# A four-layer graph network: the self term of layer 0 goes onto a copy of the diagonal blocks, and the order of some blocks changes

## The chip, the cores and the metric

The kernel runs on one core of a Trainium2 chip. All data is float32. The metric is the device time in microseconds (us) of one execution; the time before is the median of three runs. The engines are PE (matmul; its weight loads are listed as PEld), ACT, DVE, POOL (GpSimd) and SP, which only issues transfers here.

## The reference

Sixteen graphs of 512 nodes with 128 features go through four layers, each `x = layernorm(x + layer(x, adj))`. Cut to what matters here:

```python
# layer 0
agg = epsilon * x + einsum('bnm,bmd->bnd', adj, x)
h   = silu(rmsnorm(agg @ W1 + b1))              # 512 wide
out = h @ W2 + b2
# layer 1
d   = (sum(adj, -1) + 1e-5) ** -0.5             # scale of layer 1, from the rows of adj
out = d * (adj @ (d * (x @ W))) + b
# layer 2: a joint network on the first 25 nodes of each graph, five groups of joints
# layer 3
s_out, s_in = rsqrt(sum(adj, 1)), rsqrt(sum(adj, 2))       # 0 where the sum is 0
pre = xn @ W_self + (xn - s_out * (adj @ (s_in * xn))) @ W_neigh
out = softplus(pre)
```

## The kernel before

Graphs are handled in pairs: `body(t)` runs for t = 0 to 8. For t < 8 (`one` in the code) it does layer 0 of pair t, and for t > 0 (`two_`) the layers 1 to 3 of pair t-1, interleaved by hand in one list for each engine; engines meet only at semaphores. Softplus and the last norm of a pair come one body later still. `s` is the graph in the pair. The first pass (t = 0) has layer 0 alone, the last (t = 8) no layer 0.

For each graph PE transposes the adjacency in 16 blocks (`transpose_adjacency`, matmul at L480), ACT copies each row of four blocks to `adjT` (L863) and sums it. `neighbours0` (L502) is x times adjT: four matmuls of 512 columns into one PSUM bank. `self0` (L510) adds epsilon * x: POOL has put that product into `ex` (L1396), and PE transposes its four blocks on top of the same bank. ACT copies the bank to `aggT` (L872). `hidden` (L535) is four matmuls with W1 into three banks in turn; ACT adds the bias (L888) and squares (L890), in the first pass DVE adds the bias (L1137). The squares are added (`add_squares`: L1100, L1103 and L1108 on DVE, L1455 and L1506 on POOL), `sum_squares` (L546) sums over the partitions, DVE and POOL make the inverse root (L1093, L1362), `spread_rms` (L556) spreads it over the partitions, DVE multiplies (`normalise`, L1114), ACT applies SiLU (L935), `project0` (L569) multiplies by W2. DVE adds the residual `xb` = x + b2 (L1088; POOL makes `xb` at L1379, in the same memory as `ex`), takes the statistics, normalises to `x1` (L1294) and scales to `x1s` (L1299), with which `neighbours1` (L487) of the next body begins. POOL adds the bias of layer 1 in `x1b` (L1532).

The joint network is L718 (its first aggregation, from `x2`, L1046), `ygT` on ACT (L923), L739 (first weights, 20 matmuls of 50 columns in two halves, k = 0 and 1), the ReLU on DVE (`hg`, L1208), L762 and smaller steps. The product with vs of layer 3 is L626: 128x128 matmuls, each with a block of adjT as its own weights.

The scales from the degrees come from `scales()` on POOL: two additions into `pw`, two subtractions for zero sums, one power over 24 columns (L1362, output `scal`), one product. Eight of the columns are the scale of layer 1, 16 those of layer 3.

The order of POOL in a body t > 0: `ex` of both graphs, the variance chain of layer 1 (L1413 to L1419; in the last pass L1402 and L1404 for the joints alone come first), `xb(0)`, the degree of the joints, squares, scales of the final norm, inverse roots, the scales of layers 2 and 3, `xb(1)`, `scales()`, the scales of the joints, then the norm of layer 0 and `x1b`.

The loads are issued by SP at the start in one list: identity, two halves of graph 0's adjacency, x of graph 0, graph 1's adjacency, W1, epsilon, b1, x of graph 1, constants, weights.

Of the kernel before, what the change touches and what calls it, by code (L numbers as in the profile page):

```python
# [18 lines left out]
P = 128  # L19
# [45 lines left out]
def build(nc, x, adj, l0_eps, l0_w1, l0_b1, l0_rms, l0_w2, l0_b2, l1_w, l1_b, l2_w1, l2_b1, l2_w2,  # L65
# [8 lines left out]
    with ctx:  # L74
# [61 lines left out]
        ex = two("ex", [P, NB, D])  # L136
        xb = ex
# [56 lines left out]
        def flat4(tile):  # L194

            return tile[:, :, :, :].rearrange("p a s k -> p (a s k)")

# [107 lines left out]
        stat_sb = sem("stat_sb")  # L305
# [4 lines left out]
        ex_sb = sem("ex_sb")  # L310
# [55 lines left out]
        def _(sp):  # L366
# [28 lines left out]
            for half_in, at in ((adj_half_in, 0), (adj_in[0][0], NODES // 2)):  # L395
# [42 lines left out]
        def _(pe):  # L438
# [12 lines left out]
            def body(t, h, q, one, two_):  # L451
# [40 lines left out]
                def neighbours0(s, j):  # L492
# [5 lines left out]
                    if j == 0:  # L498
# [6 lines left out]
                def self0(s):  # L505
# [165 lines left out]
                if first:  # L671
# [34 lines left out]
                if one and not first:  # L706
                    self0(0)
                    for j in range(NB):
                        neighbours0(1, j)
                    self0(1)  # L710
# [32 lines left out]
                if one:  # L743
# [828 lines left out]
```

## Time and profile before

| | us |
|---|---|
| median of 3 runs | 505.07 (503.17 to 508.43) |
| the profiled execution, its own time | 504.54 |
| its span in the profile | 502.7 |
| busy in the span: PE, DVE, POOL, ACT | 469.6, 362.9, 274.8, 223.4 |
| granted PE clock, mean | 0.973 |

The profiled execution's time is its span and what lies around it, 1.84 us. A float32 matmul appears as two records of equal length ("x8" is four matmuls), a transpose as one. The chain of waits is followed back from the last instruction: each step is the work that released the next. A busy PE is a modelled time, since matmuls are pipelined; the distances in the chain are the better measure of what one costs. In windows, PEclk 1.00 is 2.4 GHz and 0.50 is 1.2 GHz, and a number between is a mean over the window.

### The profile page before, as it was taken

To read this page: it belongs to the slowest core of one execution; us is meant where nothing else is said; L and a number is where in the kernel's file an instruction comes from. 1 tells how busy PE (TensorE), PEld (TensorE's weight loads), DVE (VectorE), ACT (ScalarE), POOL (GpSimd) and SP (SyncE) were. 2 spreads that over 40 slices of the span, in tenths; PEclk is the share of its full clock that TensorE was granted. 3 is DMA by queue.
4 is the path that set the end of the run, shared out by engine and by line. 5 is a ranking of instruction groups with operands and counts; after the bars stand their busy time and mean duration, and the time that the engine had idled before them with its cause. 6 is when DMAs were issued, how large, how long until landed. Compare 5 with 4: busy or idle time off the path is not lost.

```text
span 502.7 us, 8215 instructions
## 1 busy us (share of the span) xinstructions
PE 469.6 (93%) x2888; PEld 358.0 (71%) x2888; DVE 362.9 (72%) x1199; ACT 223.4 (44%) x421; POOL 274.8 (55%) x392
## 2 busy tenths in 40 slices
PE   7877899999999999999999999999999999997891
PEld 4455559966689658986689657896489766895791
DVE  2677737885797668976597866976689766976566
ACT  3443375433852456334753447425663337513011
POOL 0364348743794367851795448842777427952522
PEclk9999999999999998999999998999999999999687
DMA  8650002400160001600042001600025001000002
GB/s 255 164 204 1 2 1 77 135 0 1 42 210 2 1 1 42 210 2 2 21 159 74 0 0 43 211 1 0 2 73 179 1 1 37 6 1 2 0 22 63
DMA packets 32751, 28.28 MB, mean 56 GB/s; under 512 B 4041, under 2 KB 24774, under 8 KB 32710
## 3 DMA queue, kind: packets, MB, share of 16 engines
q1 hardware_dynamic: 32710, 27.75, 17.1%
q8 instruction: 23, 0.38, 0.3%
q14 instruction: 18, 0.15, 0.1%
HBM read 23.55 MB, written 4.19 MB: 55 GB/s over the span
## 4 chain that ended last, share of the span: by engine, by line
PE 77%; DVE 15%; issue 3%; DMA 2%; POOL 1%; SPq 1%; ACT 0%; POOLq 0%; DVEq 0%
PE bank L626 11%; PE bank L535 11%; PE bank L502 10%; PE bank L487 9%; PE bank L569 6%; PE bank L480 5%; PE bank L762 4%; PE bank L519 3%; PE bank L638 3%; PE bank L546 3%; PE bank L739 3%; DVE hT L1114 3%; DVE x L1119 2%; PE bank L602 2%; DMA epsc<-L_gnn_epsilon 2%
## 5 line engine op out<-in xcount | busy, mean ns | idle before, releaser
L569 PE MATMUL bank<-w,hT 128*128 128x128 f32 x512 | 65.9, 277 | 3.4 <-ACT hT L935 3.3
L487 PE MATMUL bank<-adjT,x1s 128*128 128x512 f32 (+2 forms) x144 | 61.3, 547 | 3.1 <-DVE x1s L1299 3.1
L569 PEld LDWEIGHTS bank<-w,hT 128*128 128x128 f32 x512 | 60.9, 192 | 4.2 <-ACT hT L935 4.2
L535 PE MATMUL bank<-aggT,w 128*128 128x512 f32 x128 | 63.5, 620 | 0.2
L502 PE MATMUL bank<-adjT,xin 128*128 128x512 f32 x128 | 61.2, 594 | 1.1 <-DMA xin<-x 1.1
L626 PE MATMUL bank<-vs,adjT 128*128 128x128 f32 x512 | 61.5, 276 | 0.0
L935 ACT ACTIVATE hT<-hT,rmsc 128x512 f32<-128x512 f32 x64 | 42.9, 713 | 39.9 <-DVE hT L1114 39.8
L626 PEld LDWEIGHTS bank<-vs,adjT 128*128 128x128 f32 x512 | 59.5, 193 | 0.0
L863 ACT ACTIVATE adjT<-bank 128x512 f32<-128x512 f32 x64 | 37.9, 596 | 39.2 <-PE bank L480 39.2
L888 ACT ACTIVATE hT<-bank,b1c 128x512 f32<-128x512 f32 x56 | 40.5, 722 | 18.9 <-PE bank L535 18.9
L1413 POOL TENSOR_TENSOR vE<-mv,ln_eps 128x8 f32<-128x8 f32 (+1 forms) x8 | 3.8, 470 | 82.4 <-DVE mv L1038 82.4
L1532 POOL TENSOR_TENSOR x1b<-x,bl 128x512 f32<-128x512 f32 x16 | 27.9, 1743 | 35.8 <-DVE x L1294 35.8
L480 PEld LDWEIGHTS bank<-con,adjn_both 128*128 128x128 f32 x256 | 31.0, 141 | 22.9 <-issue 19.8
L1114 DVE TENSOR_TENSOR hT<-hT,bank 128x512 f32<-128x512 f32 x64 | 41.2, 675 | 4.1 <-PE bank L556 4.1
L1014 DVE TENSOR_REDUCE sums<-adjn_both 128x4 f32<-128x2048 f32 x16 | 35.9, 2278 | 8.5 <-DMA adjn_both<-adj 8.5
L890 ACT ACTIVATE sqT<-bank,b1c 128x512 f32<-128x512 f32 x56 | 40.7, 727 | 0.0
L1023 DVE SCALAR_TENSOR_TENSOR r<-bank,scal,x1b 128x128 f32<-128x128 f32 x64 | 18.2, 345 | 27.8 <-PE bank L519 27.8
L480 PE MATMUL bank<-con,adjn_both 128*128 128x128 f32 x256 | 37.9, 273 | 0.4 <-ACT adjT L863 0.4
L535 PEld LDWEIGHTS bank<-aggT,w 128*128 128x128 f32 x128 | 21.8, 194 | 22.8 <-ACT sqT L890 13.6
L1362 POOL TENSOR_TENSOR rs<-mv,half 128x4 f32<-128x4 f32 x32 | 35.0, 1092 | 2.5
L487 PEld LDWEIGHTS bank<-adjT,x1s 128*128 128x128 f32 x144 | 23.5, 191 | 16.1 <-issue 11.0
L878 ACT ACTIVATE vs<-pre 128x512 f32<-128x512 f32 x16 | 10.0, 629 | 53.9 <-DVE pre L1336 53.9
(146 smaller groups left out, 946.2 us busy)
## 6 DMA issues: line engine op xcount, KB each, us to landing
adjn_both<-adj SPq DMA_DIRECT2D x15, 1024.0 KB, 7.9
xin<-x SPq DMA_DIRECT2D x16, 256.0 KB, 7.6
out<-yout SPq DMA_DIRECT2D x16, 256.0 KB, 2.3
adjn_both<-adj SPq DMA_DIRECT2D x2, 512.0 KB, 4.1
gw<-L_gnn_W SPq DMA_DIRECT2D x1, 640.0 KB
gw<-L_gnn_W SPq DMA_DIRECT2D x5, 128.0 KB
w<-L_gnn_W SPq DMA_DIRECT2D x2, 256.0 KB, 6.1
con<-shape_constants SPq DMA_DIRECT2D x1, 268.5 KB, 8.1
```

The costliest lines, as they stand in the source:

```text
L480: last = tp(bank[j % 2][:, i * P:(i + 1) * P], adjn[s][:, i, j * P:(j + 1) * P], ident)
L487: last = mm(bank[3 + s][:, lo * P:hi * P], x1s[r][s][:, j, :], adjT[r][s][:, j, lo * P:hi * P], start=(j == 0), stop=(j == NB - 1))
L502: mm(bank[4 if s == 0 else 0][:, :], xin[q][s][:, j, :], adjT[q][s][:, j, :], start=(j == 0), stop=False)
L535: mm(hidden_bank(s, k)[:, :], w1[:, k * P:(k + 1) * P], aggT[s][:, :], start=True, stop=True).then_inc(hid_ps, 1)
L569: last = mm(b[:, i * P:(i + 1) * P], hT[s][:, k, i * P:(i + 1) * P], w2[:, k, :], start=(k == 0 and i == 0), stop=(k == HB - 1 and i == NB ...
L626: last = mm(bank[s][:, i * P:(i + 1) * P], adjT[r][s][:, j, i * P:(i + 1) * P], vs[s][:, j, :], start=(j == 1 and i == 0), stop=(j == 0 an ...
L863: A(adjT[q][s][:, j, :], bank[j % 2][:, :], ACT.Identity, accum_out=sums[q][:, 1, s, j:j + 1]).then_inc(adjT_sb, 1)
L888: A(hT[s][:, k, :], hidden_bank(s, k)[:, :], ACT.Identity, bias=b1c[:, k:k + 1]).then_inc(hid_sb, 1)
L890: A(sqT[s][:, k, :], hidden_bank(s, k)[:, :], ACT.Square, bias=b1c[:, k:k + 1]).then_inc(sq_sb, 1)
L935: A(hT[s][:, k, :], hT[s][:, k, :], ACT.Silu, scale=rmsc[:, k:k + 1]).then_inc(silu_sb, 1)
L1014: V.tensor_reduce(sums[q][:, 0, s, :], adjn[s][:, :, :], AX.X, ALU.add).then_inc(rowsum_sb, 1)
L1114: V.tensor_tensor(hT[s][:, k, :], hT[s][:, k, :], bank[1][:, :], ALU.mult).then_inc(norm_sb, 1)
```

## The change

- The product `ex` is dropped. POOL makes `epsI` = epsilon times identity once, and for each graph `adjD`: a copy of the four diagonal blocks of adjT with `epsI` added. `neighbours0` leaves the diagonal blocks out (one matmul or two for each block row, six in all), `diagonal0` does them with `adjD` as four matmuls of 128 columns in the place of `self0`. `xb` has memory of its own.
- In passes t > 0 `hidden(1, 2)` moves behind `sum_squares(0)`, between the two halves of L739 of the joint network.
- The first pass: x of graph 0 is loaded ahead of the second half of its adjacency and epsilon ahead of graph 1's adjacency; PE goes from `neighbours0(0)` to the transposes of graph 1, then `diagonal0(0)`, the first block of `neighbours0(1)` and `hidden(0)`; ACT copies graph 1's blocks ahead of `aggT(0)`; `hidden(1, 3)` goes ahead of `spread_rms(0)`, `spread_rms(1)` ahead of `project0(0, 3)`; the additions of graph 1's squares come earlier, one of them on POOL.
- `scales()` is split: `degree_sums` (8 columns, for layer 1) stays about where it was, `degree_sums3` (16 columns, for layer 3) goes to the start of POOL's next body.

```diff
+            def diagonal(tile):
+                a = tile[:, :, 0:P]
+                return bass.AP(a.tensor, a.offset, [a.ap[0], [NODES + P, NB], [1, P]])
...
+            half(adj_half_in, 0)
             sp.dma_start(xin[0][0][:, :, :], graph(x, 0)).then_inc(x_in[0][0], 16)
+            half(adj_in[0][0], NODES // 2)
...
+                sp.dma_start(epsc[:, :], row(l0_eps, 1)).then_inc(eps_in, 16)
                 sp.dma_start(adjn[1][:, :, :], graph(adj, 1)).then_inc(adj_in[0][1], 16)
                 sp.dma_start(w1[:, :], l0_w1).then_inc(w1_in, 16)
-                sp.dma_start(epsc[:, :], row(l0_eps, 1)).then_inc(eps_in, 16)
...
-                    mm(bank[4 if s == 0 else 0][:, :], xin[q][s][:, j, :], adjT[q][s][:, j, :],
-                       start=(j == 0), stop=False)
+                    for lo, hi in ((0, j * P), (j * P + P, NODES)):
+                        if lo < hi:
+                            mm(b[:, lo:hi], xin[q][s][:, j, :], adjT[q][s][:, j, lo:hi],
+                               start=(j == 0), stop=False)
...
-                    pe.wait_ge(ex_sb, a(s))
+                    pe.wait_ge(adjD_sb, a(s))
-                        last = mm(b[:, j * P:(j + 1) * P], ex[s][:, j, :], ident, start=False,
-                                  stop=(j == NB - 1), is_transpose=True)
+                        last = mm(b[:, j * P:(j + 1) * P], xin[q][s][:, j, :], adjD[s][:, j, :],
+                                  start=False, stop=(j == NB - 1))
...
                     for j in range(NB):
                         neighbours0(0, j)
-                    self0(0)
                     for j in range(NB):
                         transpose_adjacency(1, j)
+                    diagonal0(0)
+                    pe.wait_ge(adjT_sb, 2 * NB)
+                    neighbours0(1, 0)
                     for k in range(HB):
                         hidden(0, k)
                     degrees()
-                    pe.wait_ge(adjT_sb, 2 * NB)
-                    for j in range(NB):
+                    for j in range(1, NB):
                         neighbours0(1, j)
-                    self0(1)
+                    diagonal0(1)
                     sum_squares(0)
...
-                    hidden(1, 2)
+                    if first:
+                        hidden(1, 2)
...
                     if one and k == 1 and not first:
                         sum_squares(0)
+                        hidden(1, 2)
...
-                    if first:
-                        spread_rms(0)
-                        hidden(1, 3)
-                    else:
-                        hidden(1, 3)
-                        spread_rms(0)
+                    hidden(1, 3)
+                    spread_rms(0)
...
                     project0(0, 0)
+                    sum_squares(1)
                     project0(0, 1)
-                    sum_squares(1)
                     project0(0, 2)
+                    spread_rms(1)
                     project0(0, 3)
-                    spread_rms(1)
...
                 if t == 0:
+                    adjacency(1)
                     neighbours0(0)
-                    adjacency(1)
...
+                    if t:
+                        dve.wait_ge(stat3_sb, t)
                     V.tensor_scalar(flat4(zer), flat4(sums[q]), 0.0, None, ALU.is_equal).then_inc(sum0_sb, 1)
...
-                for s in range(2):
-                        pool.wait_ge(x_in[q][s], 16 * h + 16)
+                if two_:
+                    if t > 1:
+                        pool.wait_ge(tz_sb, 2 * u - 2)
+                    degree_sums3(u)
+                if one:
+                    for s in range(2):
+                        pool.wait_ge(adjT_sb, 4 * a(s))
                         if two_:
-                            pool.wait_ge(r0_sb, 2 * t - 1 + s)
-                        G.tensor_tensor(wide(ex[s][:, :, :]), wide(xin[q][s][:, :, :]),
-                                        epsc[:, 0:1].to_broadcast([P, NB * D]), ALU.mult).then_inc(ex_sb, 1)
+                            pool.wait_ge(agg_ps, 2 * t - 1 + s)
+                        G.tensor_tensor(adjD[s][:, :, :], diagonal(adjT[q][s]),
+                                        epsI[:, :].rearrange("p (o d) -> p o d", o=1).to_broadcast([P, NB, P]),
+                                        ALU.add).then_inc(adjD_sb, 1)
...
+                def degree_sums3(p):
+                    S = sums[p % 2]
+                    out3 = scal[p % 2][:, 1:3, :, :]
+                    G.tensor_tensor(pw[:, 1:3, :, :], S[:, :, :, :], zer[:, :, :, :], ALU.add).then_inc(stat3_step, 1)
...
+                    rsqrt(out3.rearrange("p a s k -> p (a s k)"), pw[:, 1:3, :, :].rearrange("p a s k -> p (a s k)"),
+                          16, stat3_step)
+                    pool.wait_ge(stat3_step, 4 * p + 4)
+                    G.tensor_tensor(out3, out3, zr[:, :, :, :], ALU.mult).then_inc(stat3_sb, 1)
```

## Rows read from the trace of the kernel before

**Rows 1.** The page's part 4, the chain that ended last, by engine.
```profile
PE 77%; DVE 15%; issue 3%; DMA 2%; POOL 1%; SPq 1%; ACT 0%; POOLq 0%; DVEq 0%
```

**Rows 2.** The chain of waits, 104 to 163 us: start, us, what.
```profile
104.89 3.44 PE bank L487 x8
...
120.49 0.44 PE bank L510 x4
...
120.93 3.44 PE bank L502 x8
...
130.92 1.13 PE bank L535 x2
...
132.04 1.05 PE bank L739 x10
...
152.73 2.68 PE bank L626 x24
...
162.32 0.86 PE bank L487 x2
```

**Rows 3.** The chain of waits in two later stretches: where the next pair begins, and the last pass.
```profile
221.00 3.44 PE bank L487 x8
...
461.59 2.60 PE bank L487 x8
```

**Rows 4.** The grouped lines: line engine operation xcount | busy us, mean ns.
```profile
L502 PEld LDWEIGHTS bank<-adjT,xin 128*128 128x128 f32 x128 | 21.4, 191 | 14.2 <-issue 12.9 <-ACT adjT L863 1.3
...
L1362 POOL TENSOR_TENSOR scal<-pw,half 128x24 f32<-128x24 f32 x8 | 33.4, 4175 | 0.0
...
L1415 POOL TENSOR_TENSOR rA<-vE,half 128x8 f32<-128x8 f32 x7 | 11.5, 1647 | 0.6
```

**Rows 5.** POOL's timeline, 104 to 163 us: start, us, instruction [idle before].
```profile
121.29 0.56 POOL L1413 TENSOR_TENSOR vE<-mv,ln_eps 128x8 f32<-128x8 f32 x1 [10.89 <-DVE mv L1038]
...
124.10 1.27 POOL L1379 TENSOR_TENSOR ex<-xin,b 128x512 f32<-128x512 f32 x1
```

**Rows 6.** ACT's timeline, 104 to 163 us.
```profile
119.67 0.60 ACT L863 ACTIVATE adjT<-bank 128x512 f32<-128x512 f32 x1 [0.61 <-PE bank L480]
...
130.70 0.43 ACT L923 ACTIVATE ygT<-bank 128x250 f32<-128x250 f32 x1
```

**Rows 7.** DVE's timeline, 104 to 163 us.
```profile
131.62 0.69 DVE L1108 TENSOR_TENSOR sqT<-sqT 128x512 f32<-128x512 f32 x1
```

**Rows 8.** Windows of 2 us: busy per engine, then granted clock.
```profile
98.00:100.00 2.00, 2.00 (x20) 2.00 (x19) 0.47 (x6) 1.86 (x3) 1.21 (x2) 1.00 0.00 0
...
194.00:196.00 2.00, 2.00 (x9) 1.45 (x8) 1.08 (x4) 1.20 (x2) 1.60 (x2) 0.54 0.24 71
...
308.00:310.00 2.00, 2.00 (x10) 1.48 (x10) 1.97 (x5) 0.14 (x1) 2.00 (x2) 0.62 0.50 154
```

**Rows 9.** The timeline of the first pass, 0 to 52 us.
```profile
12.14 2.29 DVE L1014 TENSOR_REDUCE sums<-adjn_both 128x4 f32<-128x2048 f32 x1 [3.44 <-DMA adjn_both<-adj]
...
14.25 0.65 PE L510 MATMUL bank<-con,ex 128*128 128x128 f32 x4 [1.12 <-POOL ex L1396]
...
17.24 3.60 PE L535 MATMUL bank<-aggT,w 128*128 128x512 f32 x8
...
25.84 2.84 PE L535 MATMUL bank<-aggT,w 128*128 128x512 f32 x6
...
38.40 0.60 PE L556 MATMUL bank<-con,rms 128*128 128x128 f32 x4
```

**Rows 10.** The chain of waits, first pass: the load of epsilon.
```profile
3.84 9.18 DMA epsc<-L_gnn_epsilon
```

**Rows 11.** The timeline of the last pass, 450 to 503 us.
```profile
454.51 1.77 POOL L1532 TENSOR_TENSOR x1b<-x,bl 128x512 f32<-128x512 f32 x1 [2.10 <-DVE x L1294]
...
458.53 0.20 POOL L1402 TENSOR_TENSOR vE<-mv,ln_eps 128x2 f32<-128x2 f32 x1 [2.25 <-DVE mv L1038]
...
460.21 0.71 PE L718 MATMUL bank<-ahatA,x 128*128 128x125 f32 x4 [0.17 <-DVE x L1046]
```

More of the change, by code:

```diff
@@ L134, in build @@
         scal = [sb(f"scal_{q}", [P, 3, 2, NB]) for q in range(2)]
-        ex = two("ex", [P, NB, D])
-        xb = ex
+        xb = two("xb", [P, NB, D])
+        adjD = two("adjD", [P, NB, P])
+        epsI = sb("epsI", [P, P])
         aggT = two("aggT", [P, NODES])
@@ L304, in build @@
         half_sb = sem("half_sb")
-        stat_sb = sem("stat_sb")
+        stat1_sb = sem("stat1_sb")
+        stat3_sb = sem("stat3_sb")
+        stat3_step = sem("stat3_step")
         rA_sb = sem("rA_sb")
@@ L309, in build @@
         rs3_sb = sem("rs3_sb")
-        ex_sb = sem("ex_sb")
+        epsI_sb = sem("epsI_sb")
+        adjD_sb = sem("adjD_sb")
         xb_sb = sem("xb_sb")
@@ L706, in body @@
                 if one and not first:
-                    self0(0)
+                    diagonal0(0)
                     for j in range(NB):
                         neighbours0(1, j)
-                    self0(1)
+                    diagonal0(1)
                     degrees()
@@ L937, in body @@
                 if t == 0:
-                    hidden(1, (0, 1))
-                    silu(0, (0,))
-                    hidden(1, (2,))
-                    silu(0, (1,))
-                    hidden(1, (3,))
-                    silu(0, (2, 3))
+                    hidden(1)
+                    silu(0)
                     silu(1, (0, 1))
@@ L1096, in add_squares @@
                 def add_squares(s):
-                    if t == 0:
-                        dve.wait_ge(sq_sb, 4 * s + 2)
+                    if t == 0 and s == 0:
+                        dve.wait_ge(sq_sb, 2)
                         V.tensor_tensor(sqT[s][:, 0, :], sqT[s][:, 0, :], sqT[s][:, 1, :], ALU.add).then_inc(sq01_sb, 1)
@@ L1194, in body @@
                 if t == 0:
-                    for k in range(HB - 1):
+                    for k in range(HB):
                         hidden_rows(1, k)
@@ L1217, in body @@
                         if t == 0 and k == 0:
-                            hidden_rows(1, HB - 1)
+                            add_squares(1)
                 if ending(t):
@@ L1226, in body @@
                     normalise(0, HB - 1)
-                    add_squares(1)
+                    if t:
+                        add_squares(1)
                     dve.wait_ge(ahA_ps, t + 1)
@@ L1381, in l0_input, with degree_sums @@
                                     ALU.add).then_inc(xb_sb, 1)
+                def degree_sums():
+                    pool.wait_ge(sum0_sb, t + 1)
+                    S = sums[q]
+                    G.tensor_tensor(pw[:, 0, :, :], S[:, 0, :, :], slots(deg_eps), ALU.add).then_inc(stat_step, 1)
+                    pool.wait_ge(stat_step, t + 1)
+                    rsqrt(scal[q][:, 0, :, :], pw[:, 0, :, :], 8, stat1_sb)
+                def degree_sums3(p):
+                    S = sums[p % 2]
+                    out3 = scal[p % 2][:, 1:3, :, :]
+                    G.tensor_tensor(pw[:, 1:3, :, :], S[:, :, :, :], zer[:, :, :, :], ALU.add).then_inc(stat3_step, 1)
+                    G.tensor_tensor(zr[:, 0, :, :], slots(unit), zer[:, 0, :, :], ALU.subtract).then_inc(stat3_step, 1)
+                    G.tensor_tensor(zr[:, 1, :, :], zer[:, 1, :, :], slots(unit), ALU.subtract).then_inc(stat3_step, 1)
+                    pool.wait_ge(stat3_step, 4 * p + 3)
+                    rsqrt(out3.rearrange("p a s k -> p (a s k)"), pw[:, 1:3, :, :].rearrange("p a s k -> p (a s k)"),
+                          16, stat3_step)
+                    pool.wait_ge(stat3_step, 4 * p + 4)
+                    G.tensor_tensor(out3, out3, zr[:, :, :, :], ALU.mult).then_inc(stat3_sb, 1)
                 def last_scale(p, s):
@@ L1419, in body @@
                     G.tensor_tensor(vB[b], tB[b], rA[b], ALU.mult).then_inc(l1_step, 1)
-                def scales():
-                    pool.wait_ge(sum0_sb, t + 1)
-                    if two_ and not (isinstance(t, int) and t == 1):
-                        pool.wait_ge(tz_sb, 2 * t - 2)
-                    S = sums[q]
-                    G.tensor_tensor(pw[:, 0, :, :], S[:, 0, :, :], slots(deg_eps), ALU.add).then_inc(stat_step, 1)
-                    G.tensor_tensor(pw[:, 1:3, :, :], S[:, :, :, :], zer[:, :, :, :], ALU.add).then_inc(stat_step, 1)
-                    pool.wait_ge(stat_step, 5 * t + 2)
-                    G.tensor_tensor(zr[:, 0, :, :], slots(unit), zer[:, 0, :, :], ALU.subtract).then_inc(stat_step, 1)
-                    G.tensor_tensor(zr[:, 1, :, :], zer[:, 1, :, :], slots(unit), ALU.subtract).then_inc(stat_step, 1)
-                    flat = scal[q][:, :, :, :].rearrange("p a s k -> p (a s k)")
-                    rsqrt(flat, pw[:, :, :, :].rearrange("p a s k -> p (a s k)"), 24, stat_step)
-                    pool.wait_ge(stat_step, 5 * t + 5)
-                    G.tensor_tensor(scal[q][:, 1:3, :, :], scal[q][:, 1:3, :, :], zr[:, :, :, :], ALU.mult).then_inc(stat_sb, 1)
                 if one:
@@ L1495, in body @@
                     if t == 0:
-                        scales()
                         l0_input(0)
+                        add_squares(1)
+                        degree_sums()
                     else:
@@ L1514, in body @@
                     if t:
-                        scales()
+                        degree_sums()
                 if two_:
```

14 lines of the change are left out of this document (10 added, 4 removed).

## The prediction

> **What bounds the kernel now.** I read the shares of the chain that ended last first, then the chain itself over one pair in the middle, then each engine's timeline beside it and the granted clock in windows, last the first and the last pass. PE carries 77% of the chain, DVE 15% [rows 1]. Between 104.89 and 162.32 us, one pair, the chain is nearly unbroken PE work: what PE does less of there is won, and what POOL, ACT and DVE do matters only where PE comes to wait for it. A pair takes 57.43 us (162.32 - 104.89) [rows 2], the next one 58.68 (221.00 - 162.32) [rows 3]. The reader is to see that the longer one contains a stretch at 194 us in which the granted clock is 0.54 [rows 8]; the shorter has no such stretch.
>
> **Part 1, the diagonal blocks (all 16 graphs).** Per graph PE now does four `neighbours0` matmuls of 512 columns (each recorded as two passes), 3.44 us for x8, that is 430 ns a pass, and four transposes of `ex`, 0.44 us [rows 2]: 3.88 us. Afterwards it does six off-diagonal pieces (384, 128+256, 256+128, 384 columns) and four diagonal ones of 128. The columns stay 2048. A pass of 128 columns takes 111.7 ns (2.68 / 24) [rows 2], one of 384 takes 325 (2.60 / 8) [rows 3]; 256 lies midway, 218. So 4 x 325 + 4 x 218 + 4 x 111.7 off the diagonal, 8 x 111.7 on it: 1.30 + 0.87 + 0.45 + 0.89 = 3.51 us. Gain 0.37 us a graph, 0.74 a pair, 5.2 us over the seven pairs after the first (the first is part 4).
> Bounds: each piece loads its weights anew, and a load lasts 191 ns [rows 4], more than a pass of 128 columns. Were loads not hidden, the twelve passes of 128 would cost 80 ns more each, 0.96 a graph, and the gain would be a loss of 0.59. The row against that is L626: its 24 passes each have weights of their own and still come every 111.7 ns [rows 2]. I take that.
> The Trainium skill, page "TensorE: Matmul & The Clock Gate", section "Back-to-back issue gap", says that in a stream of load and matmul the spacing is set by both, about 81 ns at 128 columns where an isolated one would take 56; this speaks against cutting 512 columns into short pieces. By that ratio a short pass would be about 160 ns, an estimate, and part 1 would lose, which is rival B at a lower price (506.9 us); L626's 111.7 ns disagrees.
>
> **Part 2, POOL.** The product `ex` goes; an addition over 128x512 comes, which waits for the transposed graph on ACT. Nearest rows: the addition of a bias, 1.27 us beside a quiet DVE [rows 5], 1.77 beside a busy one [rows 11]. Graph 0: its four blocks are ready by 113.3 us and `diagonal0(0)` is due near 119: hidden. Graph 1: the last block is written at 119.67 + 0.60 = 120.27 [rows 6], so `adjD` is ready by 121.6 to 122.1; PE first does three microseconds of off-diagonal pieces from 120.6 and needs it at 123.2: hidden with 1 us to spare. What queues behind it on POOL is the variance chain at 121.29 [rows 5], late by 0.3 to 0.8 us; its reader is DVE's `x2` after the degree work, which has 2 us, and PE's L718 after that. Zero, and 0.5 us a pair if that cover is gone.
> The scales: one power over 24 columns takes 4.175 us, over 8 columns 1.647 [rows 4], so 0.158 us a column, and 16 columns take about 2.9. The 8-column part stays in place; the 16-column part with four small additions, about 3.9 us together, goes to the next body's start, into an idle stretch of 10.89 us from 110.4 to 121.29 [rows 5], whose room the two additions also share. Zero in passes 1 to 7. DVE's new waits for it (`zer`, `l3_values`) come over 10 us later.
>
> **Part 3, order in passes 1 to 7.** `hidden(1,2)` moves behind `sum_squares(0)`. The old short wait ahead of it goes: 1.13 us for x2 at 130.92 where 0.86 is its work, 0.27 [rows 2]. Late next: L739 now starts behind `ygT`, ready at 130.70 + 0.43 = 131.13 [rows 6], with PE free at 130.89: 0.24 plus a signal. With 1.05 us of L739 [rows 2] PE is at 132.24, the sum of squares on DVE ready at 131.62 + 0.69 = 132.31 [rows 7]: 0.12. ReLU on `hg` then starts 0.1 later. Net +0.1 us a pair, +0.7 in all; bounds -2 (the 0.27 alone, seven times) and +5 (ACT gets `hidden(1,2)` about 1 us later and hides none of it in five passes).
>
> **Part 4, first pass.** `diagonal0(0)` needs epsilon; it landed 9.18 us after its issue [rows 10] and held PE 1.12 us at 14.25 [rows 9]. It is now issued ahead of graph 1's matrix, and PE goes on to graph 1's transposes instead. These are late next: that matrix is there at 12.14 [rows 9], 0.45 later with one more issue ahead. Sixteen transposes with ACT's copies take 2.8 us: 15.4. Then ACT's `aggT(0)` 0.6, beside PE's first piece for graph 1: `hidden(0,0)` at 16.1 instead of 17.24 [rows 9], 1.15 gained. Until `hidden(1,0)`, formerly 25.84 [rows 9], PE has 0.65 (piece moved ahead) + 0.37 (part 1) less: 23.7, 2.15 gained. Then `add_squares(1)` no longer stands behind four multiplications on DVE: its first addition, 0.69 as a like one [rows 7], goes to POOL, the rest right behind the first multiplication, so the sum is there before PE wants it; and `spread_rms(1)` goes ahead of `project0(0,3)`, which is 8 passes x 111.7 ns = 0.89. That adds 1.58: `spread_rms(1)` at 34.7 against 38.40 [rows 9]. Gain 3.7 us; the multiplications of graph 1, its projection and its norm hang on it, in their old order to the pass's end. Bounds: 1.1 (only the wait on epsilon) to 5 (also the two additions, 1.4, off DVE's path).
>
> **Part 5, last pass.** Here POOL has no idle stretch. It ends `x1b` at 454.51 + 1.77 = 456.28 and takes up the variance of the joints at 458.53 [rows 11]. The moved 16-column part now stands between: 456.28 + 3.9 = 460.2, so the joints' variance starts 1.65 us late. Behind it hang DVE's `x2` and PE's L718 at 460.21 [rows 11], with everything behind it in PE's order. +1.65 us; bounds 0 and +4 (the pause also costs two stretches of low clock, at the price of part 6).
>
> **Part 6, the clock.** In two of the seven pairs the windows show the clock between its two levels, 0.54 and 0.62 as a mean over 2 us [rows 8]: it fell from 2.4 to 1.2 GHz for some 3 us, after L739 and L546; price 1.25 us each (58.68 - 57.43). `hidden(1,2)` now stands inside that stretch. I count one gone, -1.2; bounds -2.5 (both) and +6.2 (all seven pairs get it).
>
> **Sum.** -5.2 + 0.7 - 3.7 + 1.65 - 1.2 = -7.75 us. The profiled execution took 504.54 us (span 502.7 and 1.84 around it), so 496.8; the median of the runs is 505.07, 0.5 above: **497.3 us**, 1.5% faster. About 1%, 5 us, is what a measurement of this kernel can tell from no change.
>
> **Rivals.**
> A, small gain: the first pass wins only the wait on epsilon (-1.1 instead of -3.7) because DVE, not PE, paces its second half. For it: `spread_rms(1)` at 38.40 comes 12.6 us after `hidden(1,0)` [rows 9], far more than PE's work between them. Against: DVE's own work comes earlier too. -7.75 + 2.6 + 1.2 (no clock stretch saved) = -3.95: 501.1 us. Chance 0.20.
> B, slower: weight loads bind in the short pieces. Place: `neighbours0` and `diagonal0` of all graphs. If a pass of 128 took 191 ns, 16 x 12 = 192 passes x 80 ns = 15.4 us, so 512.7 us. The rest of the sum is used up at 7.75 / 192 = 40 ns more, so from 152 ns a pass on it is slower than before. Against it stands L626; for it only that the loads here are 191 ns. Chance 0.04.
> C, the clock: the new short waits of part 3 make PE fall to 1.2 GHz in all seven pairs: 497.3 + 1.2 + 6.2 = 504.7 us, no change. For it: one stretch at 0.54. Against: windows of 128-column matmuls stand at 1.00 [rows 8]. Chance 0.08.
> D, larger gain: both clock stretches go and the last pass hides the moved power: 497.3 - 1.2 - 1.65 = 494.4 us. It lies in the forecast's range. Chance 0.13.
> That the change does not do what it says is only possible in part 2, and would show as a wait of PE at `diagonal0`: within C's size.
> The Trainium skill, page "GPSIMD Engine Reference", section "Key points", says that GpSimd contends with VectorE instructions of two SBUF inputs; the trace has both ends, 1.27 and 1.77 us for a like addition, and by the slower the spare time above is 1 us still.
>
> **How the numbers follow.** Forecast 0.55, A 0.20, B 0.04, C 0.08, D 0.13. The range reaches from D less a microsecond to A plus one: 492.5 to 502.0. Faster by over 1% (below 500.0): forecast and D and a third of A, 0.74; same 0.20; slower 0.06.
>
> **What would show it.** L510 gone; six and four pieces for each graph in about 3.5 us; passes of 128 columns at 112 ns. PE never waits on POOL at `diagonal0`. Pair length 56.8 us where no low clock falls in. First `hidden(1,0)` near 23.7, `spread_rms(1)` near 34.7 us. In the last pass a POOL power of 2.9 us ahead of the joints' variance and a PE gap of 1.9 us before L718. Wrong would be: short passes above 150 ns, pairs at or above 57.4, a first pass that ends less than 2 us earlier.

## The result and the profile after

The changed kernel takes 502.03 us in the median of 20 runs (499.93 to 508.9), the kernel before, beside it on the same chip, 505.47 (502.77 to 508.49). The ratio is 0.9927, with an interval of 0.9907 to 0.9947: 0.7% faster, less than half of the 1.5% that was forecast, and just above the range, which ended at 502.0. Medians here and below take in every run, while the ratios leave out runs more than 1.5% above the fastest of their kernel. The profiled execution took 500.9 us, its span is 498.9 against 502.7 before. That is 3.8 us less where the sum had 7.75.

The added code shifts the line numbers. In the changed kernel L492 is the transposes, L499 `neighbours1`, L517 `neighbours0`, L525 `diagonal0`, L550 `hidden`, L561 `sum_squares`, L571 `spread_rms`, L641 the product with vs; in the joint network L734 is the first aggregation, L757 the first weights, L766 a pair of transposes, L776 the matmuls behind `hg`. In the experiments' kernels the same lines can stand a few numbers lower: in order_back the first weights are L755 and the matmuls behind `hg` L774, in diag_alone `neighbours1` is L494.

The chain by engine and one of the grouped lines, from the page of the changed kernel:

```profile
PE 73%; DVE 11%; ACT 8%; issue 3%; DMA 2%; POOL 2%; SPq 0%; POOLq 0%; DVEq 0%; ACTq 0%
...
L1439 POOL TENSOR_TENSOR adjD<-adjT,epsI 128x512 f32<-128x512 f32 x16 | 20.3, 1269 | 46.8 <-ACT adjT L877 46.8
```

`adjD` takes 1.27 us, the lower of the two bounds. ACT's 8% of the chain replaces PE's: over `hidden(0)` the chain now runs through ACT's additions and squares up to `ygT`. It ends there in a wait of PE of some 0.3 us, as part 3 forecast (0.24 and a signal).

The chain of waits, 101 to 276 us (start, us, what), answers to [rows 2, 3]. It holds one pair, the starts of the next two, and the stretch where the second of these is held up:

```profile
101.46 3.44 PE bank L499 x8
...
116.23 0.89 PE bank L525 x8
117.12 2.60 PE bank L517 x12
119.72 0.89 PE bank L525 x8
...
127.00 1.32 PE bank L757 x10
128.32 0.92 PE bank L561 x8
129.24 0.97 PE bank L550 x2
130.21 1.05 PE bank L757 x10
131.26 0.28 PE bank L766 x2
131.54 0.86 PE bank L550 x2
132.40 0.44 PE bank L571 x4
132.84 2.17 PE bank L776 x20
...
158.06 1.29 PE bank L499 x3
...
214.65 3.44 PE bank L499 x8
...
242.43 1.21 PE bank L550 x2
243.63 2.00 PE bank L757 x10
245.64 0.54 PE bank L766 x2
246.18 1.71 PE bank L550 x2
247.90 0.85 PE bank L571 x4
248.75 2.75 PE bank L776 x20
...
274.54 1.72 PE bank L499 x4
```

L499 is `neighbours1`, with which a pair begins; the first number is its start. A graph now costs 2.60 + 0.89 = 3.49 us. An undisturbed pair takes 158.06 - 101.46 = 56.60 us and so does the next (214.65 - 158.06 = 56.59), against 57.43 before [rows 2]. The one behind them takes 274.54 - 214.65 = 59.89. The six lines at 242 us say where: each against its twin at 129 us (for L776 the one at 132.84), 1.21 - 0.97 = 0.24, 2.00 - 1.05 = 0.95, 0.54 - 0.28 = 0.26, 1.71 - 0.86 = 0.85, 0.85 - 0.44 = 0.41, 2.75 - 2.17 = 0.58. Together 3.29 us, the whole difference of 59.89 and 56.60. Nothing waits in these lines; the matmuls run slower, those wholly inside at half speed (L550 at 246.18: 1.71 against 0.86). Of the 3.29 us only 0.24 is `hidden(1,2)`, the block that was moved; the rest stood there before too. The windows say why (busy time of PE, PEld, DVE, ACT, POOL, then the granted clock, the DMA share and GB/s), and answer to [rows 8]:

```profile
242.00:244.00 2.00, 2.00 (x10) 1.32 (x10) 1.55 (x7) 0.78 (x2) 1.48 (x3) 0.76 0.34 102
244.00:246.00 2.00, 2.00 (x11) 2.00 (x11) 0.32 (x1) 0.94 (x2) 1.92 (x3) 0.50 0.56 169
246.00:248.00 2.00, 2.00 (x5) 0.86 (x5) 1.31 (x4) 0.07 (x1) 0.57 (x1) 0.50 0.00 0
248.00:250.00 2.00, 2.00 (x13) 2.00 (x11) 1.22 (x3) 1.98 (x3) 0.72 (x1) 0.54 0.00 0
```

For 6.8 us, from about 243 to 250, PE works at 1.2 GHz, and once more from about 359 in the pair that begins at 331; PE is busy throughout. The price, 3.3 us, is about half of the stretch's length: nothing absorbs any of it. Before, the two stretches in pairs lasted 3.4 us and cost 1.25 each, less than half, because there the chain waits for DVE's `hg` anyway (see order_back).

The timeline of the first pass answers to [rows 9], that of the last pass to [rows 11]:

```profile
13.10 1.09 PE L492 MATMUL bank<-con,adjn_both 128*128 128x128 f32 x8 [0.38 <-DMA adjn_both<-adj]
...
17.35 3.70 PE L550 MATMUL bank<-aggT,w 128*128 128x512 f32 x8
...
25.22 2.82 PE L550 MATMUL bank<-aggT,w 128*128 128x512 f32 x6
...
35.74 0.43 PE L571 MATMUL bank<-con,rms 128*128 128x128 f32 x2
...
451.72 2.91 POOL L1378 TENSOR_TENSOR scal<-pw,half 128x16 f32<-128x16 f32 x1
...
456.55 0.71 PE L734 MATMUL bank<-ahatA,x 128*128 128x125 f32 x4 [1.82 <-DVE x L1056]
```

`hidden(0,0)` starts at 17.35, no earlier than before: graph 1's transposes wait until 13.10 for its matrix, which was there at 12.14 before. The gain arises later, 0.6 us at `hidden(1,0)` and 2.66 at `spread_rms(1)`. The last pass has the power of 2.91 us and the pause of PE of 1.82.

The account of the span, with the starts of the first and the last pair from PE's timeline (before 46.39 and 395.17, after 43.78 and 390.88): the first pass -2.61; six pairs at -0.83 each, -5.0; the low clock in them +3.3 (after 2 x 3.3, before 2 x 1.25 and one pair of 58.22 instead of 57.43, at a granted clock of 1.00: in it four operations of DVE ahead of `hg`, `yout`, take 2.13 us instead of 1.03, behind 0.40 of issue, and why isn't known); the seventh pair -0.83 and the last pass +1.3. Sum -3.8, which is 498.9 - 502.7.

### The profile page after: what moved, and what is told of

Its sections match the earlier page's. It is cut to its first block, busy times and chain, and to the rows that moved or that the text cites. A ratio compares the mean times of both kernels' runs of the same rounds, so it can differ in the third digit from the quotient of the medians.

```text
span 498.9 us, 8519 instructions
## 1 busy us (share of the span) xinstructions
PE 467.2 (94%) x3016; PEld 377.0 (76%) x3016; DVE 360.6 (72%) x1198; ACT 224.7 (45%) x421; POOL 290.4 (58%) x402
## 4 chain that ended last, share of the span: by engine, by line
PE 73%; DVE 11%; ACT 8%; issue 3%; DMA 2%; POOL 2%; SPq 0%; POOLq 0%; DVEq 0%; ACTq 0%
PE bank L641 11%; PE bank L499 10%; PE bank L517 8%; PE bank L584 6%; PE bank L550 6%; PE bank L492 5%; PE bank L757 4%; PE bank L776 4%; ACT hT L902 3%; ACT sqT L904 3%; PE bank L653 3%; PE bank L525 3%; PE bank L561 3%; PE bank L534 3%; DVE x L1129 3%
## 5 line engine op out<-in xcount | busy, mean ns | idle before, releaser
L550 PE MATMUL bank<-aggT,w 128*128 128x512 f32 x128 | 64.4, 628 | 0.0
L499 PE MATMUL bank<-adjT,x1s 128*128 128x512 f32 (+2 forms) x144 | 61.3, 547 | 3.1 <-DVE x1s L1313 3.1
L641 PE MATMUL bank<-vs,adjT 128*128 128x128 f32 x512 | 61.3, 275 | 0.0
L641 PEld LDWEIGHTS bank<-vs,adjT 128*128 128x128 f32 x512 | 59.3, 192 | 0.0
L517 PE MATMUL bank<-adjT,xin 128*128 128x384 f32 (+2 forms) x192 | 48.1, 381 | 0.0
L1439 POOL TENSOR_TENSOR adjD<-adjT,epsI 128x512 f32<-128x512 f32 x16 | 20.3, 1269 | 46.8 <-ACT adjT L877 46.8
L492 PEld LDWEIGHTS bank<-con,adjn_both 128*128 128x128 f32 x256 | 31.2, 143 | 19.6 <-issue 14.0
L492 PE MATMUL bank<-con,adjn_both 128*128 128x128 f32 x256 | 38.3, 276 | 1.2 <-ACT adjT L877 0.8
L1378 POOL TENSOR_TENSOR scal<-pw,half 128x8 f32<-128x8 f32 (+1 forms) x16 | 36.5, 2280 | 1.3
L499 PEld LDWEIGHTS bank<-adjT,x1s 128*128 128x128 f32 x144 | 23.5, 191 | 16.1 <-issue 11.0
L550 PEld LDWEIGHTS bank<-aggT,w 128*128 128x128 f32 x128 | 21.8, 195 | 17.3 <-issue 8.8
```

Of the source, the lines that this page charges most:

```text
L492: last = tp(bank[j % 2][:, i * P:(i + 1) * P], adjn[s][:, i, j * P:(j + 1) * P], ident)
L499: last = mm(bank[3 + s][:, lo * P:hi * P], x1s[r][s][:, j, :], adjT[r][s][:, j, lo * P:hi * P], start=(j == 0), stop=(j == NB - 1))
L517: mm(b[:, lo:hi], xin[q][s][:, j, :], adjT[q][s][:, j, lo:hi], start=(j == 0), stop=False)
L550: mm(hidden_bank(s, k)[:, :], w1[:, k * P:(k + 1) * P], aggT[s][:, :], start=True, stop=True).then_inc(hid_ps, 1)
L641: last = mm(bank[s][:, i * P:(i + 1) * P], adjT[r][s][:, j, i * P:(i + 1) * P], vs[s][:, j, :], start=(j == 1 and i == 0), stop=(j == 0 an ...
L1378: G.tensor_tensor(out_, in_, half[0:in_.shape[0], 0:n], ALU.pow).then_inc(what, 1)
```

## The experiments

The main theory: the changed kernel's work in a pair is about what was forecast, and what is missing went to stretches of low clock, which are longer with `hidden(1,2)` in its new place. Rivals: the last pass costs more than it shows (late scales); the diagonal blocks gain less than the chain says; the first pass gives its gain back. And one that says the low clock is brought by the new short matmuls or waits themselves. Each kernel ran beside the kernel before, and the ratios are to that.

**order_back.** The changed kernel with `hidden(1, 2)` in its old place, ahead of the joint network's first weights:

```diff
-                    if first:
-                        hidden(1, 2)
+                    hidden(1, 2)
...
                         sum_squares(0)
-                        hidden(1, 2)
```

> The changed kernel with hidden(1,2) back ahead of the joint network's first weights; all else as changed. Theory (the new place makes each stretch at 1.2 GHz longer, about 6 us instead of 3.5, and dearer, 3.3 us instead of 1.25, while a pair without one is as good): pairs without a low stretch 56.6 to 56.8 us, a pair with one at most 58.2, median near 498.5 us (-3.5 against the changed kernel). Rival (the dearer stretches come from the shifted phase or from the diagonal blocks, not from the place of hidden(1,2)): pairs with one still near 59.9, median 501 to 502.5.

Measured: 497.85 us (497.39 to 509.97, seven runs), ratio 0.9846 [0.9806, 0.9886]. The profiled execution, one of its longer ones at 504.1 us, has low stretches in four of seven pairs; its chain around one of them:

```profile
306.48 1.16 PE bank L755 x10
...
307.92 1.56 PE bank L550 x2
309.48 0.85 PE bank L571 x4
310.33 2.72 PE bank L774 x20
```

Such a pair takes 57.91 us, a free one 56.67: price 1.24 us, where it is 3.3 in the changed kernel. Most of the difference is length: this stretch lasts 3.4 us, half of which is 1.7. The rest, some 0.45 us, is slack: without a stretch the chain of this kernel goes through DVE to `hg` just ahead of L774, and PE would wait there anyway. The changed order has used up that slack. One pair of this execution, though, had a stretch of nearly 14 us (188 to 202 us) and took 61.72, which nothing here explains.

The length of a stretch goes with the order in every profile. In the four kernels that have the changed order without idle matmuls (the changed one, late_scales, first_back, loads_back) each pair stretch lasts 6.7 or 6.8 us, two in each, eight in all. In the five with the old order (before, order_back, order_late, diag_alone, diag_padded) sixteen last 3.4 us, three nearly 14, and none between. Why the move doubles the length isn't shown.

What undoing the move is worth in the whole kernel is less clear. It saves 0.07 us of work a pair (56.60 against 56.67), and by these seven runs its reversal gains 4 us. But order_late below, which differs from order_back in the last pass alone and should be faster still, has a median of 502.38 over twelve runs. The nineteen runs of the two together have their median at 502.21, no better than the changed kernel's 502.03. Without idle matmuls the old order has cheaper stretches but more of them.

**late_scales.** The changed kernel, the 16-column scales behind the joints' variance in the last pass:

```diff
-                    degree_sums3(u)
+                    if one:
+                        degree_sums3(u)
...
                     G.tensor_tensor(rA[:, :, 0:1], vE[:, :, 0:1], slots(half)[:, :, 0:1], ALU.pow).then_inc(rAj_sb, 1)
+                    degree_sums3(u)
```

> The changed kernel, but in the last pass POOL makes the 16 scale columns after the joints' variance and not before it; all other passes as changed. Theory (the power stands in the path of the last pass): the PE gap ahead of L734 shrinks from 1.8 to about 0.2 us, the last pass is 1.3 to 1.7 us shorter, median near 500.6 us. Rival (the low clock of the last pass begins where it did and eats it): the last pass less than 0.5 us shorter.

Measured: 501.65 us (499.34 to 505.06), ratio 0.9935 [0.9904, 0.9966]. Its timeline of the last pass:

```profile
458.13 0.71 PE L734 MATMUL bank<-ahatA,x 128*128 128x125 f32 x4 [0.28 <-DVE x L1056]
```

The pause of PE is 0.28 instead of 1.82 us, as it should be. The last pass, from the start of L499 to the end of the span, is 1.4 us shorter (50.0 against 51.4), as expected. In the total nothing of it can be seen: this execution has three stretches of nearly 7 us at low clock (33, 132 and 419 us), one more than the changed kernel's and in the first pass, and the spread over runs is larger than the effect.

**diag_alone.** The kernel before with the diagonal blocks (parts 1 and 2, first half, with memory of its own for `xb`) and nothing else of the change.

> The kernel before with the diagonal blocks alone: adjD on POOL and the split matmuls, old order in every pass, scales in one part. Theory: 0.37 us less for each graph, pairs without a low stretch 56.7 us, low stretches as dear as before (1.25), median near 499.5 to 500.5 us (-5.5). Rival (the diagonal blocks bring the dear stretches): pairs with one near 59.9, median 503 or more.

Measured: 506.2 us (500.16 to 513.65), ratio 0.9981 [0.9942, 1.002]. Pair starts in its chain:

```profile
108.14 3.44 PE bank L494 x8
...
164.81 3.44 PE bank L494 x8
...
337.32 3.44 PE bank L494 x8
...
395.24 3.44 PE bank L494 x8
```

The first pair here takes 56.67 us, the next 56.68, 0.75 less than before's 57.43, where 0.74 was forecast for part 1. The last shown takes 57.92, as do the two ahead of it and the one behind it: each has a low stretch of 3.4 us, four in all, where before had two, in its third and fifth pair. The price of a stretch is 1.24 here too. Part 1's gain is in the work, and most of it is not in the time. The expectation of 499.5 to 500.5 was a miss: it took the number of stretches to stay. Its rival, dear stretches from the diagonal blocks, is out too.

**first_back.** The changed kernel with the first pass (loads and orders) as before.

> The changed kernel with the first pass in its old order (loads, PE, ACT, DVE, POOL); all else as changed. Theory (the first pass earned 2.6 us): the chain reaches the first full pair 2 to 2.6 us later, median near 504.4 us. Rival (the phase of the low stretches decides more than that): within 1 us of the changed kernel, either way.

Measured: 502.29 us (500.76 to 508.88), ratio 0.9963 [0.9934, 0.9992], against 0.9927 with the new first pass. By the ratios the first pass is worth 0.36%, 1.8 us; the intervals overlap. The median, 502.29, is far from the 504.4 that was expected, the ratio less so. Its pairs, 56.59 and twice 59.9, are those of the changed kernel: the long pairs belong to the order in the pairs, not to the first pass.

**order_late.** order_back and late_scales together.

> The changed kernel with hidden(1,2) back in its old place and POOL's 16 columns behind the joints' variance in the last pass. Theory (both act where they stand): the last pass is 1.3 us shorter than with the old place of hidden(1,2) alone, runs without a low stretch in the pairs end near 496 us, pairs without one take 56.7 us. Rival (when the low stretches fall decides alone): median not below 497.4 us, runs spread over more than 8 us.

Measured: 502.38 us (496.0 to 511.74), ratio 0.9909 [0.9869, 0.9948]. Its fastest run, 496.0, is under any of order_back, its spread of 15.7 us is the widest of all. The profiled execution (510.59 us, the second longest) has low stretches in six of seven pairs, two of them nearly 14 us long, in pairs of 61.7 us. The expected rival, a median not below 497.4 and a spread over 8 us, is what came. It decides nothing on the scales, and it takes away the certainty from order_back's median.

**diag_padded.** diag_alone with one idle matmul of 440 columns a pass, so that a pair is as long as before; it does no work that anything reads:

```diff
                     self0(1)
+                    mm(bank[1][:, 0:440], warm[:, 0:P], warm[:, 0:440], start=True, stop=True)
                     degrees()
```

> The diagonal blocks alone in the kernel before, and one idle matmul of 440 columns (no result used) in each of passes 1 to 7 behind the second diagonal, which takes back 0.74 us: a pair without a low stretch takes 57.4 us again. Theory L (the length of a pair decides how often a stretch at 1.2 GHz comes back): stretches as in the kernel before, in about every second pair, 0 to 3 in a run, median 504 to 505.5 us, spread under 7 us. Rival C (the short pieces themselves bring the stretches): stretches in most pairs still, median 508 us or more.

Measured: 506.01 us (503.21 to 509.48), ratio 1.0025 [0.9996, 1.0055]. Pair starts in its chain:

```profile
108.40 3.44 PE bank L494 x8
...
165.81 3.44 PE bank L494 x8
...
224.47 3.44 PE bank L494 x8
...
281.91 3.44 PE bank L494 x8
```

57.41, 58.66, 57.44, and 58.66 again behind them: with the pair length of the kernel before comes its pattern: no two pairs with a stretch stand side by side, and there are three in all. Over all runs the granted clock says the same, with medians of 0.970 here, 0.967 for the kernel before beside it, and 0.952 for diag_alone. The diagonal blocks are all in place, so their short matmuls alone don't bring the low clock. How often the stretches come back then follows the length of the pair, the first of the two theories that the expectation weighs. That the idle matmul acts as work on PE and not by its length wasn't tested; it stands at 184.8 us, 11 us ahead of the stretch at 195.

**filled.** order_late with two idle matmuls of 256 columns around `sum_squares(0)`, between the two halves of the joint network's 50-column matmuls, in passes 1 to 7:

```diff
                     if one and k == 1 and not first:
+                        mm(bank[0][:, 0:256], warm[:, 0:P], warm[:, 0:256], start=True, stop=True)
                         sum_squares(0)
+                        mm(bank[0][:, 0:256], warm[:, 0:P], warm[:, 0:256], start=True, stop=True)
```

> As order_late, with two idle matmuls of 256 columns (no result used) for each of passes 1 to 7, one on either side of sum_squares(0), in the stretch of the joint network's thin matmuls. Theory (low stretches begin there, because PE does little between the halves of L754): no pair has a low stretch, all pairs take 57.1 to 57.6 us, the runs lie within 3 us of each other, near 500 us. Rival (they begin whatever stands there): stretches as in order_late, and 0.5 to 0.9 us more for each pair.

Measured: 495.44 us (494.63 to 498.86), ratio 0.9834 [0.9792, 0.9877]. The chain of one pair with its start and the next one's, and windows over the joint network:

```profile
105.16 3.44 PE bank L499 x8
...
131.55 1.05 PE bank L757 x10
132.60 0.50 PE bank L751 x2
133.10 0.79 PE bank L561 x8
133.88 0.54 PE bank L753 x2
134.42 1.05 PE bank L757 x10
...
162.28 3.44 PE bank L499 x8
```

```profile
132.00:136.00 4.00, 4.00 (x31) 3.68 (x31) 2.53 (x10) 2.11 (x4) 2.53 (x3) 1.00 0.23 70
...
308.00:312.00 4.00, 4.00 (x35) 3.81 (x34) 3.77 (x9) 3.96 (x6) 3.69 (x8) 1.00 0.09 28
```

L751 and L753 are the idle matmuls, 1.04 us of PE's time on the chain. A pair takes 57.12 us, 0.45 more than a free pair of order_back (the rest fills PE's wait for `hg`), every pair from the second on the same within 0.02, and the granted clock is 1.00 in all of them. This kernel does more than order_late in each pair and is 7 us faster in the median (0.75% by the ratios, whose intervals just overlap), with a spread of 4.2 instead of 15.7 us. It has six runs against twelve. It came out 4.6 us under the 500 that was expected.

**loads_back.** The changed kernel with x of graph 0 loaded behind the second half of its adjacency again.

> The changed kernel with x of graph 0 loaded behind the second half of its adjacency again, epsilon still ahead of graph 1. Theory (x ahead of it makes both adjacency loads land about a microsecond later, which took 1 us of the first pass): PE's first transposes at 5.7 us instead of 6.7, second half's at 7.2 instead of 9.0, graph 1's at 12.6 instead of 13.1, first full pair 0.5 us earlier, median within 1 us of the changed kernel. Rival (the landing times vary by themselves): the same times as in the changed kernel.

Measured: 501.66 us (499.55 to 506.77), ratio 0.9938 [0.9906, 0.997], no difference. The second half's transposes start at 7.72 instead of 9.03 us, but graph 1's at 13.68 instead of 13.10: what the first pass waits for is the landing of graph 1's matrix, and it did not come earlier as was expected. That expectation was a miss.

**after_filled.** The changed kernel, in its own order, with the same two idle matmuls.

> The changed kernel with its own order, and in each of passes 1 to 7 two idle matmuls of 256 columns (0.5 us together, into a bank nobody reads), one ahead of sum_squares(0) and one behind it. Nothing else differs; no result changes. Clock theory (the stretches of low clock among the 50-column and 1-column matmuls of the joint net are what the changed kernel lost): they go, so every pair takes 56.60 + 0.45 = 57.05 us or near it, and the profiled time is 500.9 - 2 x 3.3 (two stretches) + 7 x 0.45 = 497.5 us; median 496 to 499.5, mean clock 0.975 or above, spread under 4 us. Rival (the low clock comes whatever PE does there, or its gain in the filled version came from the order and the late scales): the idle matmuls only add work, two or more pairs still take 3.3 us longer, median 502.0 + 3.2 = 505.2 us.

Measured: 503.36 us (500.99 to 508.21), ratio 0.9979 [0.9949, 1.0008]. `hidden(1,2)` in its chain, free and in a stretch, and the start and end of the pair with the second:

```profile
134.15 0.86 PE bank L550 x2
...
220.24 3.44 PE bank L499 x8
...
249.22 1.71 PE bank L550 x2
...
279.30 3.44 PE bank L499 x8
```

A miss: pairs take 57.38 us, not 57.05, since this order has little slack for the idle matmuls to fill (0.78 added of 1.04), and the median is nearer the rival's 505.2 than to the 496 to 499.5 that were expected. The clock is hardly better: one stretch in a pair lasts 3.4 us (the 1.71 at 249 us), one in the last of the seven pairs 6.8 (at 422 us), and there is one at 33 us. The first is worth a look. Its pair takes 279.30 - 220.24 = 59.06 us, 1.68 more than a free one, which is half of 3.4 in full; the 6.8 us cost 3.33. So in the changed order a stretch costs half of its length, in the old one 0.45 us less. By the ratios the idle matmuls make the changed kernel 0.5% slower (0.9979 against 0.9927).

**before_filled.** The kernel before with the two idle matmuls.

> The kernel before with the same two idle matmuls of 256 columns around sum_squares(0) in passes 1 to 7. Clock theory: the two stretches in pairs (1.25 each) and the hiccup pair (0.8) go, each pair takes 57.43 + 0.45 = 57.9 us: 504.5 - 2.5 - 0.8 + 3.2 = 504.4 us, the same as before within its uncertainty, with a narrower spread and a mean clock of 0.98. So the gain that the filling brings is small where the stretches are cheap (before) and large where they are dear (after). Rival (the idle matmuls help by something other than the clock, equally in both kernels): 500 us or less. Rival (they are only added work): 508.2 us.

Measured: 506.62 us (505.54 to 511.9), ratio 1.0047 [1.002, 1.0075]. Five pairs take 57.88 us and none shows a low clock, as expected; the sixth is 58.67. That long pair stayed, which the expectation had counted out: of the 1.1 us that the profiled 505.54 is above it, 0.8. The idle matmuls cost 3.2 us (7 x 0.45) and give back the 2.5 of two stretches. By the ratio the kernel is 0.5% slower, clear of 1: where stretches are cheap the idle matmuls lose, they don't help by themselves.

**filled_early and after_filled_late.** The other two of four combinations of order and scales, all with idle matmuls: filled with the scales where the change has them, and after_filled with the late scales.

> The kernel called filled (hidden(1,2) back ahead of the joint net, two idle matmuls of 256 columns around sum_squares(0)), but with the 16-column scales at the start of the last pass's body, where the change has them. So against filled it differs in the scales alone, against after_filled in the place of hidden(1,2) alone. If the order is what keeps the clock up: pairs of 57.12 us as in filled, no stretch of low clock in a pair, and the last pass 1.3 to 1.8 us later than in filled: median 497 us (495.9 to 498.5). If the late scales were what made filled fast: near after_filled, 501 us or more.

> The kernel called after_filled (the change's order, with the two idle matmuls), but with the 16-column scales behind the joints' variance in the last pass. Pairs of 57.38 us as in after_filled. If the order is what separates filled (495.4 us) from after_filled (503.4): 501.5 to 503.5 us, the last pass 0 to 1.8 us shorter. If the late scales are: 497.5 us or less.

| with idle matmuls | scales as in the change | late scales |
|---|---|---|
| `hidden(1,2)` as in the change | 503.36, 0.9979 [0.9949, 1.0008] | 501.09, 0.9908 [0.9876, 0.9939] |
| `hidden(1,2)` as before | 498.43, 0.9859 [0.9811, 0.9907] | 495.44, 0.9834 [0.9792, 0.9877] |

Down each column the old order is 4.9 and 5.7 us faster (the ratios say 1.2% and 0.7%), along each row the late scales 2.3 and 3.0 us (0.7% and 0.25%, the latter within the intervals). The kernels with the old order have six runs each, the others twelve. Work explains 1.8 of the order's share (7 x 0.26, pairs of 57.12 against 57.38) and 1.5 of the scales' (the pause of 1.82 against 0.28). The rest of the order's share goes with the clock: its median over the runs is 0.978 and 0.980 with the old order, 0.973 twice with the new. The rest of the scales' share stays open. In filled_early's profile no pair has a low stretch, in after_filled_late's there is one of nearly 7 us. filled_early did as its first expectation said; after_filled_late came 0.4 us under its range.

## Why the prediction was wrong, step by step

- **Part 1, right.** 3.49 us a graph against 3.51. Short pieces of 128 columns take 0.89 / 8 = 0.111 us, with weights of their own, where a quarter of a 512-column pass is 430 / 4 = 0.108: rival B's 191 ns and the 152 from which it would decide don't occur. The Trainium skill, page "TensorE: Matmul & The Clock Gate", section "Back-to-back issue gap", lets short matmuls with their own loads pay for the loads; here the trace disagrees: neither the pieces (0.111 us) nor L641 (2.68 / 24 = 0.112) do.
- **Part 2, right.** `adjD` 1.27 us, no wait of PE at `diagonal0`. The power over 16 columns took 2.91 us (about 2.9 forecast).
- **Part 3, small as forecast, but of the other sign.** By the free pairs the new order gains 0.07 us a pair, forecast was a loss of 0.1. That it is nearly neutral in work hid that it isn't in clock.
- **Part 4, mechanism right, size off.** -2.6 in place of -3.7. The term that failed is "`hidden(0,0)` at 16.1 instead of 17.24": it came at 17.35 and gained nothing. The end of the transposes was nearly right, since the matrix came half a microsecond later than forecast (13.1) but its transposes were quicker: `diagonal0(0)` starts behind them at 15.61, where 15.4 was said. But the sum lets ACT's `aggT(0)` follow at once and leaves out `diagonal0(0)` itself, whose eight passes take 0.89 us. What the orders on DVE and PE add between `hidden(1,0)` and `spread_rms(1)`, 2.04 us (2.66 - 0.62), is more than the 1.58 forecast. Rival A, by which nothing of that would come, fails.
- **Part 5, about right.** +1.3 of 1.65; the pause is 1.8 (forecast 1.9).
- **Part 6, the step that failed.** "`hidden(1,2)` now stands inside that stretch. I count one gone, -1.2." None went. Two remained, twice as long (6.8 us instead of 3.4), at 3.3 us each: half of the length, since the new order also has no slack behind it. That is +4.1 for the stretches instead of -1.2, less 0.8 for a long pair of before that went. The bound, +6.2, held it; the price in it, 1.25, was taken from before's order though the step itself changed length and slack. order_back shows the price in the old order, 1.24.
- **The difference, added up.** Against the sum, the work in the pairs (parts 1 and 3, seven times -0.83) came out 1.3 better than the -4.5 forecast, part 4 was 1.1 worse, part 5 0.3 better, and the clock with the long pair (+3.3 for -1.2) 4.5 worse: 4.0 in all, the 3.95 us (7.75 - 3.8) that are missing. The range in the recorded text is also added wrongly at its lower end: D less a microsecond is 493.4, not 492.5.
- By its number rival A comes nearest, 501.1 us, but that is luck: no stretch of low clock was saved, as it says, but its reason, a first pass that gains only 1.1 us, is not what happened. In kind C is nearest: the low clock eats the gain. But it had a stretch in all seven pairs, and its reason, the new short waits, is not it: the wait of 0.30 us ahead of L757 stands in every pair, and only two have a stretch, in which PE waits nowhere. Kernels of the old order, without that wait, have up to six.

Shown by runs: the work saved per pair, the price of a stretch in either order, and that a filled joint network keeps the clock in the pairs of the old order. Open: why a stretch is twice as long in the changed order, why one of the old order lasts 3.4 us in most pairs and nearly 14 in a few, why the first pass has one in some executions (33 us) and not in others, how much of the 2 to 3 us of the late scales is chance, and whether the old order alone, without idle matmuls, is faster at all.

## What to carry to other kernels

Before blocks are moved around a place of low clock, price the stretch as it will be afterwards. On an engine that never waits in it, a stretch costs half of its length (3.3 us of 6.8, 1.68 of 3.4), and slack behind it takes some off (1.24 of 3.4 in the old order). Both length and slack can change with the order, so the price of the kernel before is no bound. If a loop's pairs are not all of one length, compare the longest with the shortest line by line, and try an idle matmul or two among the small ones, in more than one order: here they cost 0.5% in the kernel before and as much in the changed one, and with the old order and the rest of the change give the fastest version (filled, 1.7% under the kernel before where the changed one is 0.7% under it), which does more work than the one without. And don't trust the median of a few runs where single runs differ by the number of such stretches: order_back looked 4 us faster until order_late ran.

## What the runs showed of the hardware

- TensorE fell to 1.2 GHz while it was busy the whole time: 2.00 of 2.00 us in the windows from 242 on. The clock is 1.00 up to 243 us and 0.51 as a mean over the microsecond behind it. Just before, PE did matmuls of 50 columns and of one from 240.19 to 242.43 (L757 and L561), and then the first part of `hidden(1,2)`, 512 columns, as it does in every pair, with or without a stretch. The Trainium skill, page "TensorE: Matmul & The Clock Gate", section "HAM oscillation — how this bites in real kernels", tells of a clock that falls after waits for data; the trace shows a fall without a wait.
- Two idle matmuls of 256 columns among those thin ones left the granted clock at 1.00 in all pairs of the profiles of filled, filled_early and before_filled, but not in after_filled (two stretches) and after_filled_late (one).
- A stretch at 1.2 GHz with PE busy throughout costs half of its length: 59.06 - 57.38 = 1.68 us for 3.4, 60.71 - 57.38 = 3.33 for 6.8 (both in after_filled).
- How often the low stretches came, in the seven pairs of a profile: two where a free pair takes 57.43 us (before), three at 57.41 (diag_padded), four at 56.67 (diag_alone, order_back) and six in order_late, which has the order of order_back, two at 56.60 in each of the four kernels with the changed order. So the length of a pair doesn't settle it alone.
